# Layer 1's quarter tile becomes each field's square, and its split product takes one matmul pass in place of two

**Profiler page.** The page is one execution under the profiler, slowest core; times in us unless marked ns, Lnnn a source line. Parts: engine busy times, 40 slices in busy tenths (PEclk is TensorE's granted clock), DMA queues, the critical chain, the costliest instruction groups (busy, mean ns, idle before and its releaser), DMA issues.

```text
span 454.7 us, 6389 instructions
## 1 busy us (share of the span) xinstructions
PE 444.9 (98%) x1652; PEld 308.4 (68%) x1652; DVE 426.9 (94%) x418; ACT 321.2 (71%) x419; POOL 394.7 (87%) x145
## 2 busy tenths in 40 slices
PE   8999959999999999999999999999999999999998
PEld 4644636777777777777777777777777777776764
DVE  3879849999999999999999999999999999998997
ACT  5554627868687695868769586886958778586662
POOL 0262748989999999999999999999999999998995
PEclk9999999999999999999999999999999999999999
DMA  7999999996959689495967949697795954721100
GB/s 263 235 207 226 210 216 230 215 231 156 230 125 232 138 183 229 109 237 112 234 141 177 235 105 220 131 221 157 172 226 120 220 123 100 147 51 43 30 17 2
DMA packets 22945, 75.68 MB, mean 166 GB/s; under 512 B 5779, under 2 KB 5907, under 8 KB 18836
## 3 DMA queue, kind: packets, MB, share of 16 engines
q1 hardware_dynamic: 22932, 75.52, 75.5%
HBM read 59.51 MB, written 0.00 MB: 131 GB/s over the span
## 4 chain that ended last, share of the span: by engine, by line
PE 68%; DVE 11%; issue 6%; DMA 6%; POOL 4%; ACT 2%; SPq 2%; DVEq 0%; POOLq 0%
PE y_ps L984 17%; PE y_ps L971 12%; PE y_ps L991 12%; PE y_ps L973 12%; PE y_ps L979 8%; DVE z L711 5%; PE y_ps L997 4%; POOL zl L662 4%; PE y_ps L949 3%; DMA w_raw<-w_dram 3%; DMA a_rep<-x_sb 3%; DVE zx_ps L711 2%; DVE zl L815 1%; ACT zh L560 1%; DVE a_rep L696 1%
## 5 line engine op out<-in xcount | busy, mean ns | idle before, releaser
L662 POOL TENSOR_TENSOR zl<-z,zh 128x1024 fp32r<-128x1024 f32 (+1 forms) x135 | 386.2, 2903 | 34.2 <-ACT zh L560 34.1
L711 DVE TENSOR_TENSOR z<-a_ps,b_fac 128x1536 f32<-128x1536 f32 (+3 forms) x138 | 247.0, 1799 | 13.6 <-issue 6.3
L560 ACT ACTIVATE zh<-z 128x1024 fp32r<-128x1024 f32 (+1 forms) x135 | 168.7, 1249 | 97.5 <-DVE z L711 97.1
L991 PE MATMUL y_ps<-zl,w_high 128*128 128x512 f32 x315 | 136.0, 524 | 0.6 <-POOL zl L662 0.6
L971 PE MATMUL y_ps<-zh,w_high 128*128 128x512 f32 x315 | 125.0, 397 | 4.9 <-ACT zh L560 4.9
L973 PE MATMUL y_ps<-zh,w_low 128*128 128x512 f32 x315 | 123.5, 392 | 0.0
L991 PEld LDWEIGHTS y_ps<-zl,w_high 128*128 128x128 f32 x315 | 59.0, 188 | 55.6 <-issue 44.7
L984 PE MATMUL y_ps<-z,w_raw 128*128 128x512 f32 x188 | 95.8, 591 | 0.0
L971 PEld LDWEIGHTS y_ps<-zh,w_high 128*128 128x128 f32 x315 | 59.2, 188 | 19.1 <-issue 5.8
L973 PEld LDWEIGHTS y_ps<-zh,w_low 128*128 128x128 f32 x315 | 59.4, 188 | 13.4 <-issue 0.4
L711 DVE TENSOR_TENSOR zx_ps<-a_ps,b_fac 128x512 f32<-128x512 f32 x86 | 59.3, 690 | 0.0
(11 more groups left out here) (77 smaller groups left out, 294.8 us busy)
## 6 DMA issues: line engine op xcount, KB each, us to landing
b_fac<-xt_dram SPq DMA_DIRECT2D x52, 512.0 KB, 8.2
shifted<-xt_dram SPq DMA_DIRECT2D x60, 256.0 KB, 4.8
a_rep<-x_sb SPq DMA_DIRECT2D x91, 128.0 KB, 3.7
shifted<-xt_dram SPq DMA_DIRECT2D x60, 128.0 KB, 5.1
b_fac<-xt_dram SPq DMA_DIRECT2D x16, 256.0 KB, 10.0
a_rep<-x_sb SPq DMA_DIRECT2D x62, 64.0 KB, 3.2
shifted<-x_dram SPq DMA_DIRECT2D x2, 512.0 KB, 5.9
w_raw<-w_dram SPq DMA_DIRECT2D x1, 640.0 KB, 10.0
```

The costliest lines, as they stand in the source:

```text
L560: nc.scalar.activation(zh[:, slot, 0:end - native, :], z[:, slot, native:end, :], ACT.Copy).then_inc(zh_ready, 1)
L662: nc.gpsimd.tensor_tensor(zl[:, slot, 0:end - native, :], z[:, slot, native:end, :], zh[:, slot, 0:end - native, :].bitcast(F32), ALU.subtract
L711: return nc.vector.tensor_tensor(dst, factor.unsqueeze(1).to_broadcast(list(dst.shape)), others, ALU.mult)
L991: mm = nc.tensor.matmul(y, wh[layer][:, w, :], zl[:, slot, t, :], start=False, stop=end_here)
```

**Timings so far.**

| what | value |
| --- | --- |
| time, median of 3 runs | 458.27 us (457.59 to 459.41) |
| span of the profiled execution | 454.7 us |
| TensorE matmul busy | 444.9 us, 98% |
| VectorE busy | 426.9 us, 94% |
| GpSimd busy | 394.7 us, 87% |
| ScalarE busy | 321.2 us, 71% |
| chain that ended last | TensorE 68%, VectorE 11%, issue 6%, DMA 6%, GpSimd 4% |

**Computes.**

```python
def _cin(x0, conv_params, split_flags):          # x0: 512 x 32 fields x 16
    B, _, D = x0.shape
    x = x0
    results = []
    for (W, b), split in zip(conv_params, split_flags):
        h = x.shape[1]
        z = jnp.einsum('bhd,bmd->bhmd', x, x0).reshape(B, h * x0.shape[1], D)
        xk = jax.nn.relu(jnp.einsum('oc,bcd->bod', W, z) + b[None, :, None])
        if split:
            half = xk.shape[1] // 2
            x, xk = (xk[:, :half], xk[:, half:])
        else:
            x = xk
        results.append(xk)
    return jnp.sum(jnp.concatenate(results, axis=1), axis=2)
y = _cin(...) @ Wo.T + bo                        # layers: 128x1024, 128x2048, 128x2048
```

**Modification.** The shifts of the four full tiles become 1 to 16, and the quarter tile becomes shift 0, each field's square. ScalarE's Square writes it twice from the loaded fields, as f32 to PSUM and rounded to SBUF, in place of the copy that rounded VectorE's product. One `scalar_tensor_tensor` of VectorE then writes minus the high part in three row blocks and the low part in the fourth, and a weight tile made to match, with signs and low parts by row block, does the quarter tile in one pass. Both other full tiles are split by GpSimd; VectorE's product into `zx_ps` for layer 1 goes away. The loads of the fifth tile's fields go away; the starting code gets one more operation on the weights.

```diff
-X_TILE = {1: 2, 2: 3, 3: 3}
-POOL_TILE = {1: (3,), 2: (1, 1, 1, 1), 3: (1, 0, 1, 0)}
+X_TILE = {2: 3, 3: 3}
+POOL_TILE = {1: (2,), 2: (1, 1, 1, 1), 3: (1, 0, 1, 0)}
...
-XT = GT + 2
-XQ = GT
-XREP = GT + 1
+XT = GT + 1
+XREP = GT
...
                     sp.dma_start(shifted[Q * r:Q * r + Q, bass.ds(place, GT * CH)],
-                                 rows_of(c, GT * r, [[CH, Q]], [[1, GT * CH]])).then_inc(x_loaded, 16)
-                    load_ends(c, r, place)
...
+                                 rows_of(c, GT * r + 1, [[CH, Q]], [[1, GT * CH]])).then_inc(x_loaded, 16)
+                    sp.dma_start(shifted[Q * r:Q * r + Q, bass.ds(place + XREP * CH, CH)],
+                                 rows_of(c, 0, [[CH, Q]], [[1, CH]])).then_inc(x_loaded, 16)
...
-            load_x0(XQ, XREP, x0_loaded[2])
...
+            def squares(c, slot, part):
+
+                done = dve_tiles_before(c) - 1
+                if not isinstance(done, int) or done > 0:
+                    act.wait_ge(zxl_ready, done)
+                act.wait_ge(x_loaded, c * (16 * X_DMAS))
+                fields = shifted[:, bass.ds((c % XSLOTS) * (XT * CH) + XREP * CH, CH)]
+                for to in (zx_ps[:, ZX_BANK[0], :], dve_part("high", 0, slot, part)):
+                    square = nc.scalar.activation(to, fields, ACT.Square)
+                square.then_inc(zxh_ready, 1)
...
-                if by_dve:
+                if by_dve and layer > 1:
                     done = e - held
...
-                nc.vector.tensor_tensor(dve_part("low", pos, slot, end - native), zx_ps[:, ZX_BANK[pos], :],
-                                        dve_part("high", pos, slot, end - native).bitcast(F32), ALU.subtract
+                low, high = (dve_part(kind, pos, slot, end - native) for kind in ("low", "high"))
+                if layer == 1:
+                    nc.vector.scalar_tensor_tensor(low, zx_ps[:, ZX_BANK[pos], :], cols_sb[:, 5:6], high.bitcast(F32),
+                                                   ALU.mult, ALU.subtract).then_inc(zxl_ready, 1)
+                    return
...
-                            nc.vector.tensor_tensor(wq[Q:2 * Q, 0, :], wq_raw[Q:2 * Q, 0, :],
-                                                    wq[Q:2 * Q, 0, :].bitcast(F32), ALU.subtract).then_inc(wq_made, 1)
+                            dve.wait_ge(cols_loaded, 16)
+                            nc.vector.tensor_scalar(wq[:], wq[:].bitcast(F32), cols_sb[:, 6:7], None, ALU.mult
+                                                    ).then_inc(wq_signed, 1)
+                            dve.wait_ge(wq_signed, 1)
+                            nc.vector.scalar_tensor_tensor(wq[:], wq_raw[:, 0, :], cols_sb[:, 7:8], wq[:].bitcast(F32),
+                                                           ALU.mult, ALU.add).then_inc(wq_made, 1)
...
-                    by_pool = end - native - QUARTER[layer]
+                    by_pool = end - native
...
-                    if layer == 1:
-                        nc.tensor.matmul(y, wq[:, 0, :], zh[:, slot, by_pool, :], start=False, stop=False)
-                    if by_dve:
+                    if by_dve and layer > 1:
...
-                    if layer == 1:
-                        mm = nc.tensor.matmul(y, wq[:, 1, :], zl[:, slot, by_pool, :], start=False,
-                                              stop=(last and not by_dve))
                     if by_dve:
                         pe.wait_ge(zxl_ready, e + 1)
-                        mm = nc.tensor.matmul(y, wh[layer][:, x_weights, :], dve_part("low", pos, slot, x_part),
-                                              start=False, stop=last)
+                        weights = wq[:] if layer == 1 else wh[layer][:, x_weights, :]
+                        mm = nc.tensor.matmul(y, weights, dve_part("low", pos, slot, x_part), start=False, stop=last)
                     mm.then_inc(group_used, 1)
```

More of the change, by code:

```diff
@@ L133, in dve_tiles_before, with products_before @@
     return i * DVE_PER_ITER + (sum(by_dve for k in range(3) for *_, by_dve in dve_tiles(k)) - 3 * DVE_PER_ITER)
+def products_before(i, k=0):
+    here = sum(by_dve for layer, _, by_dve in dve_tiles(i)[:k] if layer > 1)
+    if isinstance(i, int) and (i < 3 or i > NCHUNK):
+        return here + sum(by_dve for n in range(i) for layer, _, by_dve in dve_tiles(n) if layer > 1)
+    per_iter = DVE_PER_ITER - sum(BY_DVE[1])
+    first = sum(by_dve for n in range(3) for layer, _, by_dve in dve_tiles(n) if layer > 1)
+    return i * per_iter + (first - 3 * per_iter + here)
 def dve_tiles(i):
@@ L238, in cin_kernel @@
         wl = {layer: sb(f"w{layer}_low", [P, spl[layer], P], F32R) for layer in (1, 2, 3)}
-        wq = sb("wq", [P, 2, P], F32R)
-        cols_sb = sb("cols_sb", [P, 5])
+        wq = sb("wq", [P, P], F32R)
+        cols_sb = sb("cols_sb", [P, 8])
         bo_sb = sb("bo_sb", [1, 1])
@@ L297, in cin_kernel @@
         wq_rounded = sem("wq_rounded")
+        wq_signed = sem("wq_signed")
         wq_made = sem("wq_made")
-        x0_loaded = (sem("x0_loaded"), sem("x0_rest_loaded"), sem("x0_fifth_loaded"))
+        x0_loaded = (sem("x0_loaded"), sem("x0_rest_loaded"))
         x_loaded = sem("x_loaded")
@@ L366, in load_x @@
                     sp.dma_start(shifted[Q * r:Q * r + Q, bass.ds(place, GT * CH)],
-                                 rows_of(c, GT * r, [[CH, Q]], [[1, GT * CH]])).then_inc(x_loaded, 16)
-                    load_ends(c, r, place)
-            def load_ends(c, r, place):
-                ends = shifted[Q * r:Q * r + Q, bass.ds(place + XQ * CH, 2 * CH)].rearrange("p (t n) -> p t n", t=2)
-                sp.dma_start(ends, rows_of(c, Q // 2, [[CH, Q]], [[Q // 2 * CH, 2], [1, CH]])).then_inc(x_loaded, 16)
+                                 rows_of(c, GT * r + 1, [[CH, Q]], [[1, GT * CH]])).then_inc(x_loaded, 16)
+                    sp.dma_start(shifted[Q * r:Q * r + Q, bass.ds(place + XREP * CH, CH)],
+                                 rows_of(c, 0, [[CH, Q]], [[1, CH]])).then_inc(x_loaded, 16)
             def load_b(c, parts=None):
@@ L379, in load_b @@
                 if not isinstance(c, int) or c >= BSLOTS:
-                    sp.wait_ge(zx_ready, dve_tiles_before(c))
+                    sp.wait_ge(zx_ready, products_before(c))
                     sp.wait_ge(z_ready, groups_before(c))
@@ L547, in _ @@
             act.wait_ge(w1_rest_summed, 1)
-            nc.scalar.activation(wq[:], wq_raw, ACT.Copy).then_inc(wq_rounded, 1)
+            nc.scalar.activation(wq[:], wq_raw[:, 0, :], ACT.Copy).then_inc(wq_rounded, 1)
             round_w(1, 0)
@@ L561, in body @@
                                              ).then_inc(zh_ready, 1)
-                        if by_dve:
-                            act.wait_ge(zx_ready, e + 1)
+                        if layer == 1:
+                            squares(i, slot, end - native)
+                        elif by_dve:
+                            act.wait_ge(zx_ready, products_before(i, k) + 1)
                             nc.scalar.activation(dve_part("high", pos, slot, end - native), zx_ps[:, ZX_BANK[pos], :], ACT.Copy
@@ L609, in body @@
                         act.wait_ge(z_ready, groups_before(i))
-                        act.wait_ge(zx_ready, dve_tiles_before(i))
+                        act.wait_ge(zx_ready, products_before(i))
                     if pos == 0 and exists(i - 1):
@@ L786, in product @@
                                                 w1_sb[:, GT + NAT1:2 * GT, :], ALU.add).then_inc(w1_rest_summed, 1)
-                        dve.wait_ge(x0_loaded[2], 16)
-                        multiply(z_fifth[:].unsqueeze(1), factor, others[:, XQ:XQ + 1, :]).then_inc(z_fifth_ready, 1)
+                        multiply(z_fifth[:].unsqueeze(1), factor, others[:, XREP:XREP + 1, :]
+                                 ).then_inc(z_fifth_ready, 1)
                     return
@@ L814, in subtract @@
                 dve.wait_ge(zxh_ready, e + 1)
-                nc.vector.tensor_tensor(dve_part("low", pos, slot, end - native), zx_ps[:, ZX_BANK[pos], :],
-                                        dve_part("high", pos, slot, end - native).bitcast(F32), ALU.subtract
+                low, high = (dve_part(kind, pos, slot, end - native) for kind in ("low", "high"))
+                if layer == 1:
+                    nc.vector.scalar_tensor_tensor(low, zx_ps[:, ZX_BANK[pos], :], cols_sb[:, 5:6], high.bitcast(F32),
+                                                   ALU.mult, ALU.subtract).then_inc(zxl_ready, 1)
+                    return
+                nc.vector.tensor_tensor(low, zx_ps[:, ZX_BANK[pos], :], high.bitcast(F32), ALU.subtract
                                         ).then_inc(zxl_ready, 1)
@@ L967, in body @@
                     x_part = end - native
-                    x_weights = splits.index((g, X_TILE[layer])) if by_dve else None
+                    x_weights = splits.index((g, X_TILE[layer])) if by_dve and layer > 1 else None
```

(20 more changed lines are left out.)

**Forecast.** The prediction took TensorE to bound the steady part and full DMA engines the start: 458.3 - 3.4 (passes) - 0.6 (loads, net) = 454.3 us, 8 times in 10 between 452.3 and 457.0 us.

**Outcome.** Faster: a run takes 1.3% less time than it did.

| | before | changed |
| --- | --- | --- |
| time, median | 458.19 us (457.59 to 459.41) | 452.00 us (450.74 to 452.94) |
| span of the profiled execution | 454.7 us | 449.9 us |

The ratio of the times is 0.9874, with a 95% interval of 0.9851 to 0.9896: 1.26% faster, 5.8 us of 458.19 (4.8 to 6.8); the two medians are 6.2 us apart. The median of 452.00 us lies 0.3 us under the lower end of the predicted range (452.3), the 458.27 us known ahead times the ratio, 452.5 us, just inside it. The gain is half as large again as the forecast 4.0 us.

The account below looks back on a forecast made before the run.

Parts of the forecast that it names:

- TensorE sets the pace, the others stay behind it: Steady part, 200 to 227 us: TensorE busy 27.00 us; GpSimd's 26.09 us and VectorE's about 26.1 stay behind, though closely.
- The little that it takes off for waits: Steady part: a small deduction, given no size, for waits that VectorE and GpSimd close behind TensorE may bring.
- A pass is worth 0.23 us in each of 15 iterations, 3.4 us in all, all of it on the path: Layer 1's group in the 15 split iterations: 7 passes for 8, 0.23 us each, 3.4 us off the end.
- The dropped loads give 0.6 us net: At the start, where DMA engines are full: 256 KB less ahead of the weights and per chunk, 0.6 us net.
- The load ahead of the weights: Starting code: a 256 KB load goes, 1.0 us at 250 GB/s, some of which should reach TensorE.
- VectorE's new low part costs as much as the old one: VectorE, each split iteration: the low part costs as much as the subtraction it replaces; one 0.69 us product goes.
- ScalarE gains one operation of 0.59 us, and its squares could make high parts late: ScalarE: one more operation of about 0.59 us, held by 6.8 us idle per stretch; squares between groups might delay high parts.
- The slower end: Late high parts: waits 0.5 us beyond the pass's gain in 15 iterations, 458.3 + 15 x 0.27 = 462.4 us; slower: 0.04.

**Why the prediction was right in its main mechanism and low in its size.**

The kernel became 5.8 us faster by the ratio where 4.0 us were forecast. Two causes add up, each shown by a run that undid it alone: the matmul pass that layer 1's group lost in each iteration, and the loads that the square made needless. The pass is the main one by the traces: of the 4.8 us between the two profiled executions, 1.4 us are there when TensorE resumes after a stall ahead of iteration 3 (at 65.54 us for 66.97 before), and 3.4 us come in the 13 iterations after it, 0.27 us in each steady one. With one pass put back the steady iteration took 26.64 us again, as before the change, in place of 26.37, and the time rose from 452.0 to 454.8 us. With the loads put back alone it rose to 453.7 us, at an unchanged iteration of 26.37 us; with the loads taken from the kernel before alone that kernel fell to 454.9 us, where before had 457.8 us on the same chip. By these times the pass gives 2.8 us in the run that put it back, and 4.3 us (2.9 to 5.7) in the run that put the loads back and so kept only the lost pass of the two; the loads give between 1.7 and 2.9 us. These times alone would not say which of the two is larger.

Point by point:

- *TensorE sets the pace, the others stay behind it.* Right, and VectorE only just. The changed kernel's TensorE is busy for 27.00 of 27.00 us from 200 to 227 us. With VectorE's product of 0.68 us put back alone, VectorE was busy for 26.94 us of that window, and the iteration took 26.41 us and not 26.64: the product did not set the pace before. But there VectorE was busy for 263.65 of the 264.14 us of ten iterations, so with the product left in, the pass gave 0.23 us and not 0.27. (The forecast took a window of 27 us for an iteration, which lasted 26.64 us; in an iteration GpSimd is busy for 25.8 us, before and after. The little that it takes off for waits is not in its sum.)
- *A pass is worth 0.23 us in each of 15 iterations, 3.4 us in all, all of it on the path.* About right in the sum, with errors both ways. The period fell by 0.27 us, and adding one pass gave back just that, so 0.04 us more than the distance of two matmuls in layer 1's group. The starts on TensorE's timeline show where the 0.04 us lie: split passes that follow each other are 230.1 ns apart on average, over ten iterations before and with the pass put back, and 229.65 ns in the changed kernel; over the 85 split passes of an iteration that makes 0.04 us. Why they are closer stays open. The other error is that not every pass counts in full: two of them, in iterations 1 and 2, come before a stall of TensorE that transfers end, and with the pass put back TensorE resumed after that stall 65.89 - 65.54 = 0.35 us later than in the changed kernel, less than two passes cost. 13 x 0.27 = 3.5 us is left behind the stall, close to the 3.4 us forecast for all.
- *The dropped loads give 0.6 us net.* This term was mis-sized: 1.7 to 2.9 us. It was worked out from the 256 KB ahead of the weights and an unpriced share of the rest, and it is the other way round. The load ahead of the weights gave next to nothing: TensorE began layer 1's split group of iteration 1 at 28.48 us for 28.55 us before, as it was busy with unsplit groups until then. The 256 KB less per chunk shortened the one stall that the steady part has ahead of it, before iteration 3, where TensorE waited 4.92 us before and 4.01 us after. There the copies of layer 1's result land 11.65 us after they are issued, for 13.33 us before, among the loads of two later chunks; with the loads put back alone they took 12.86 us and the stall 5.22 us. That wait stands in the trace of before, and the chain behind it leads to a DMA; the forecast gave it no price of its own. With the pass put back, so that the passes are as many as before, TensorE resumed 66.97 - 65.89 = 1.1 us earlier than before; what the medians show beyond that no trace here places.
- *VectorE's new low part costs as much as the old one.* Nearly: 742 ns for 682 ns, with no effect on the end, as a product of 690 ns goes.
- *ScalarE gains one operation of 0.59 us, and its squares could make high parts late.* It gained 583 + 617 - 585 = 615 ns. The slower end did not come (its 0.27 us an iteration were 0.5 us of wait less the 0.23 us of the pass, not 0.5 us beyond what the pass gives, as it was worded): in the whole changed kernel TensorE waits for ScalarE's high parts once, in the stall named above, and never in the steady part. The new function also brought no table load. By the Trainium skill ("ScalarE: Activation LUTs", section "Table sets: the hidden batching unit") functions are loaded in sets and a kernel pays when it switches the set; the trace agrees that Square, Copy and Relu here need no switch, as ScalarE loads a table once, 1.28 us at 0.74 us of the span, as before.

**What to carry to other kernels.**

Where one engine issues without a gap, take the value of a removed instruction from the period of a steady iteration, not from busy shares: TensorE's share stayed where it was, and here the period moved by 0.27 us to the hundredth when one pass was taken away or put back. Ask too how far the next engine is behind: here the iteration stood at 26.41 us with VectorE's product left in, and VectorE busy for nearly all of it. Before summing a saving over all iterations, look for a stall that some of them precede: it can absorb a part of what is saved ahead of it, and it is itself where a lighter load pays. And bytes that no longer move are worth counting where the transfers are the wait, here in one stall near the start, and not where the queue is merely full.

**What the runs showed of the chip that was not expected.**

One stall near the start also goes with a spread of the times, and with TensorE's clock. In every profile here TensorE stands still for about 4 to 5 us before iteration 3, and about the end of that stall its granted clock falls to half for a while. The stretch of the kernel before, and below it that of the kernel before with its loads taken away (window, its length, TensorE busy, granted clock, DMA share, GB/s):

```profile
66.95:70.36 3.41, 3.39 (x7) 0.50 1.04 211
...
64.49:71.32 6.83, 4.79 (x8) 0.50 0.87 176
```

The mean granted clock of an execution takes few values, 1.000, 0.996 and 0.992 (or 0.993). The four profiles with a mean of 0.996 have a slow stretch of 3.4 us, the two with 0.992 one of 6.8 us. In two kernels the times go with it: the changed kernel took 450.74 us at 1.000, 451.78 and 452.23 us at 0.996, and 452.94 us at 0.992, and the kernel before with its loads taken away took 454.42 to 455.01 us at 0.996 and 456.43 and 456.77 us at 0.992. In the kernel before the groups overlap: 456.32 to 457.97 us at 0.996, and 457.10 to 460.89 us at 0.992 or 0.993. It was never at 1.000 in the 16 executions that ran beside the experiments, and at 0.992 or 0.993 in 10 of them. At 0.996 alone the medians are 457.5 us before, 452.0 changed (two executions), 453.65 with the loads back, 454.83 with the pass back, and 454.74 for the kernel before with its loads taken away: the same order and nearly the same differences, so the clock is not what makes the gain, though a shorter stall may have had a share in it. Whether the loads give 1.7 or 2.9 us stays open: at 0.996 alone it is still 1.65 and 2.8 us, so the mean clock does not explain it, and the intervals are wide (1.8 to 3.9 us where the loads were taken away alone).
